# First output products and the W_out split placed inside the last attention head

## Chip, cores and metric

The kernel runs on one core of one Trainium2 chip (trn2). The metric is the device time of one launch, in microseconds. Engines: PE is TensorE, with PEld its weight loads; DVE is VectorE, ACT is ScalarE, POOL is GpSimd, and SP only issues DMAs here.

## What is computed

```python
def _L0_attn_ref(x, ...):
    qk = x @ W_qk + b_qk                      # 8 heads of 64, q and k interleaved
    v = x @ W_v + b_v
    attn = softmax(q @ k.T * scale)
    o = attn @ v
    y = layernorm(o @ W_out + b_out) * ln_gamma + ln_beta
    return (y + x) * RSQRT2
def _L0_ffn_ref(x, ...):                      # x_prev: x moved by one row
    r = sigmoid((mu_r * x + (1 - mu_r) * x_prev) @ W_r.T)
    k = (mu_k * x + (1 - mu_k) * x_prev) @ W_k.T
    return r * (square(relu(k)) @ W_v.T)
x = x + _L0_attn_ref(layernorm(x))            # x: 8 batches, 1024 rows, 512 columns, float32
x = x + _L0_ffn_ref(layernorm(x))
```

## The kernel before

Every float32 product is made as three products of split operands: each operand is a rounded part (hi) and a remainder (lo), and lo·hi, hi·lo and hi·hi are summed, so one 128x512 output of depth 512 is 12 matmuls (L1453 to L1457). The kernel has two passes, each a block of five engine programs; a block ends when all engines have reached its end.

**The attention pass** (L54) takes the 8 batches one after the other and the 8 heads of each in turn. PE's order is written out by hand: a head makes its scores (L790) while the row maxima of the next head are found (L765, DVE L418). ACT takes the exponents (L617), POOL adds the eight tiles of exponents into `acc` (L314), PE multiplies them with v in two halves (L806: tiles 0 to 3, later 4 to 7), and `sum_rows` (L819) sums `acc` with a product of ones once POOL's seventh add is done. The last head has a program of its own on PE (`final_head`, L1017). DVE inverts its sums (L557) and multiplies (L560), ACT and POOL split the result into hi and lo (L612, L332), and SP stores both halves to scratch in HBM (L242). SP's queue of a head (`head`, L249) is: row of maxima, copies of q and k, sums, store of the head two back, inverse sums of the head before (`spread_inv`, L233). In the last batch head 5 also begins with the loads of W_out and W_r into `stage` (L257, L258).

**The mix pass** (L1048) goes over 16 chunks of 512 rows in software-pipelined steps: step g makes the first half of chunk g (o·W_out as y, layer norm, residual, second layer norm, transposes, the two mixes) and the second half of chunk g-1 (products with W_k, W_r and W_v). `over_steps` (L1157) runs step 0, which has no second half, then seven turns of a loop of two steps, then steps 15 and 16. Ahead of step 0 ACT makes the hi part of W_out (L1392) and DVE the lo part (L1299). Step 0 on PE: it waits for the split and for both loads of o (L1470, L1472), makes four y products with the transposes of W_r, W_k and W_v (L1448, four 128x128 transposes for each of 12 units) between them, waits, and transposes the normalised rows (L1507). ACT turns each unit into hi (L1382), DVE into lo (L1238). DVE's chain of step 0: add the bias and take statistics of y (L1254, L1256), aggregate (L1260), the residual (L1265, L1269, L1272; POOL has added beta to the scaled x, L1220), aggregate and scales of the next chunk (L1243 to L1250), wait for POOL's root (L1224), normalise (L1354), then for k: mix (L1289), lo part (L1295), then mix for r. In step 1 the third y product waits until DVE has stored the first one (L1477), and that store stands behind step 0's mixes in DVE's queue. ACT gives a mix its first term (L1385) and the hi part (L1390). SP's queue begins with the loads of o (L1181), the three spread vectors, mu_k and mu_r, W_k, W_v and x; one semaphore counts the five small ones, and DVE waits for all five (L1302).

W_out, W_k, o, x and b_out of the mix pass lie in areas of their own; `spare` and `stage` are the two areas that both passes use.

## Time and profile before

| | us |
|---|---|
| median of 3 runs | 2707.29 |
| lowest and highest run | 2705.14, 7025.78 |
| profiled execution, its own time | 2705.34 |
| its span in the profile | 2703.6 |
| first instruction of the mix pass | 1928.6 |

The profiled execution's time is 1.7 us more than its span. Times of the trace are counted from the start of the span. In a row of the timeline the first figure is the start and the second how long the group (x count) lasts; the brackets hold the engine's idle time ahead of it and what ended that.

### The profile page before, as it was taken

To read this page: it belongs to the slowest core of one execution; us is meant where nothing else is said; L and a number is where in the kernel's file an instruction comes from. 1 tells how busy PE (TensorE), PEld (TensorE's weight loads), DVE (VectorE), ACT (ScalarE), POOL (GpSimd) and SP (SyncE) were. 2 spreads that over 40 slices of the span, in tenths; PEclk is the share of its full clock that TensorE was granted. 3 is DMA by queue.
4 is the path that set the end of the run, shared out by engine and by line. 5 is a ranking of instruction groups with operands and counts; after the bars stand their busy time and mean duration, and the time that the engine had idled before them with its cause. 6 is when DMAs were issued, how large, how long until landed. Compare 5 with 4: busy or idle time off the path is not lost. (4 is left out here: it accounts for less than half of the span.)

```text
span 2703.6 us, 31999 instructions
## 1 busy us (share of the span) xinstructions
PE 2619.8 (97%) x11376; PEld 1792.9 (66%) x11376; DVE 1630.6 (60%) x2679; ACT 1300.5 (48%) x1833; POOL 1521.1 (56%) x819
## 2 busy tenths in 40 slices
PE   7999999999999999999999999999579999999999
PEld 5665656666565666656666666665368888888887
DVE  6555465455545555554554565455377878788785
ACT  3355346345534534543453454354355555555554
POOL 3576577567657756765775676577423333333333
PEclk9999999999999999999999999999789999999999
DMA  3221122122112212211221221122412222222220
GB/s 97 63 52 48 36 79 55 40 71 55 44 40 75 56 40 71 56 43 47 71 53 40 71 60 40 40 52 79 147 67 105 81 105 81 100 83 95 90 78 32
DMA packets 108410, 178.32 MB, mean 66 GB/s; under 512 B 22401, under 2 KB 22913, under 8 KB 108289
## 3 DMA queue, kind: packets, MB, share of 16 engines
q1 hardware_dynamic: 108288, 176.75, 22.8%
q8 instruction: 71, 1.16, 0.2%
q14 instruction: 51, 0.41, 0.0%
HBM read 92.02 MB, written 50.59 MB: 53 GB/s over the span
## 5 line engine op out<-in xcount | busy, mean ns | idle before, releaser
L324 POOL TENSOR_TENSOR acc<-acc,probs 128x1024 f32<-128x1024 f32 x384 | 914.1, 2380 | 356.7 <-ACT probs L623 332.0
L418 DVE TENSOR_REDUCE half_max<-ps_max 128x1 f32<-128x512 f32 x1024 | 684.7, 686 | 409.4 <-PE ps_max L782 401.0
L623 ACT ACTIVATE probs<-ps_st 128x1024 f32<-128x1024 f32 x512 | 521.9, 1023 | 746.7 <-PE ps_st L803 744.4
L814 PE MATMUL ps_o<-probs,v 128*64 128x512 f32 x2048 | 467.7, 598 | 0.0
L802 PE MATMUL ps_st<-qA,kA 128*128 128x512 f32 x1024 | 413.0, 403 | 5.0 <-DMA qB<-max_row 2.4
L782 PE MATMUL ps_max<-kA,qA 128*128 128x512 f32 x1024 | 399.3, 414 | 11.1 <-DVE kA L404 7.6
L803 PE MATMUL ps_st<-qB,kB 65*128 65x512 f32 x1024 | 405.5, 396 | 0.0
L814 PEld LDWEIGHTS ps_o<-probs,v 128*64 128x64 f32 x2048 | 135.7, 136 | 261.8 <-issue 246.2
L782 PEld LDWEIGHTS ps_max<-kA,qA 128*128 128x128 f32 x1024 | 187.9, 188 | 139.8 <-issue 43.3
L802 PEld LDWEIGHTS ps_st<-qA,kA 128*128 128x128 f32 x1024 | 193.5, 189 | 90.5 <-DVE qB L406 26.8
L320 POOL TENSOR_TENSOR acc<-probs 128x1024 f32<-128x1024 f32 x64 | 153.2, 2394 | 159.0 <-ACT probs L623 158.8
L404 DVE SCALAR_TENSOR_TENSOR kA<-ps_misc,bqk,kA 64x512 fp32r<-64x512 f32 x127 | 96.0, 756 | 228.2 <-ACT qA L592 228.2
L803 PEld LDWEIGHTS ps_st<-qB,kB 65*128 65x128 f32 x1024 | 193.7, 189 | 40.1
L741 PE MATMUL ps_misc<-xT_hi,wqk_lo 128*128 128x512 f32 x508 | 202.4, 398 | 5.0 <-DVE wqk_lo L451 5.0
L741 PE MATMUL ps_misc<-xT_hi,wqk_hi 128*128 128x512 f32 x508 | 202.0, 398 | 0.0
L741 PE MATMUL ps_misc<-xT_lo,wqk_hi 128*128 128x512 f32 x508 | 201.9, 398 | 0.0
L335 POOL TENSOR_TENSOR oT<-oT,spare 128x512 fp32r<-128x512 f32 x64 | 82.8, 1294 | 135.6 <-ACT spare L615 135.6
L411 DVE TENSOR_TENSOR v<-ps_misc,bv 128x512 f32<-128x512 f32 x60 | 41.5, 691 | 171.0 <-PE ps_misc L750 171.0
L1456 PE MATMUL bank<-mix_wout_hi,o_lo 128*128 128x512 f32 x256 | 103.0, 402 | 22.3 <-DMA o_lo<-o_lo_scratch 19.1
L591 ACT ACTIVATE kA<-ps_misc,bqk 64x512 fp32r<-64x512 f32 x127 | 86.6, 682 | 78.8 <-PE ps_misc L741 77.2
L1215 POOL TENSOR_TENSOR rstd_y<-mv_y,eps 128x4 f32<-128x4 f32 x16 | 3.2, 202 | 205.6 <-DVE mv_y L1260 205.6
L741 PEld LDWEIGHTS ps_misc<-xT_hi,wqk_lo 128*128 128x128 f32 x508 | 96.1, 189 | 30.8 <-DVE qB L406 5.9
(174 smaller groups left out, 4552.8 us busy)
## 6 DMA issues: line engine op xcount, KB each, us to landing
stage<-in_L_attn_x_dram SPq DMA_DIRECT2D x32, 512.0 KB, 6.0
qA<-qA SPq DMA_DIRECT2D x128, 128.0 KB, 2.3
kB<-kA SPq DMA_DIRECT2D x128, 128.0 KB, 2.4
o_hi_scratch<-spare SPq DMA_DIRECT2D x128, 128.0 KB, 2.3
o_lo_scratch<-oT SPq DMA_DIRECT2D x128, 128.0 KB, 2.4
o_hi<-o_hi_scratch SPq DMA_DIRECT2D x16, 1024.0 KB, 5.5
o_lo<-o_lo_scratch SPq DMA_DIRECT2D x16, 1024.0 KB, 7.7
xc<-in_L_attn_x_dram SPq DMA_DIRECT2D x16, 1024.0 KB, 5.2
```

The lines of the kernel that those rows point to most:

```text
L320: pool.tensor_tensor(acc[:, :], probs[:, 0, :], probs[:, 1, :], ALU.add).then_inc(acc_done, 1)
L324: pool.tensor_tensor(acc[:, :], acc[:, :], probs[:, j, :], ALU.add).then_inc(acc_done, 1)
L404: dve.scalar_tensor_tensor(kA[i][0:DH, cols], ps[DH:P, :], bqk[DH:P, hd:hd + 1], f32(kA[i][DH:P, cols]), ALU.add, ALU.subtract).then_inc(k ...
L418: dve.tensor_reduce(half_max[:, r, kh:kh + 1], ps_max[(j + 1) % 2][:, :], AX_X, ALU.max).then_inc(max_done, 1)
L591: act.activation(kA[i][DH:P, cols], ps[DH:P, :], ACT.Identity, bias=bqk[DH:P, hd:hd + 1])
L623: act.activation(probs[:, j, :], ps_st[j % 2][:, :], ACT.Exp).then_inc(exp_done, 1)
L741: ins = pe.matmul(ps[:, :], w[:, kc, h % HEADS, :, :].rearrange("p s d -> p (s d)"), xt[:, kc, cols], start=(n == 0), stop=(n == 11))
L782: pe.matmul(ps_max[(j + 1) % 2][:, :], qA[h % 2][:, r * P:(r + 1) * P], kA[h % 2][:, kh * HALF:(kh + 1) * HALF], start=True, stop=True).th ...
L802: pe.matmul(ps_st[j % 2][:, cols], kA[h % 2][:, tile], qA[h % 2][:, cols], start=True, stop=False)
L803: ins = pe.matmul(ps_st[j % 2][:, cols], kB[h % 2][:, tile], qB[h % 2][:, cols], start=False, stop=True)
L814: ins = pe.matmul(ps_o[half * DH:(half + 1) * DH, :], v[:, j, hd * DH:(hd + 1) * DH], probs[:, j, half * HALF:(half + 1) * HALF], start=(j ...
L1456: ins = pe.matmul(out, a[:, kc, a_cols], b[:, kc, b_cols], start=(i == 0), stop=(i == len(prods) - 1))
```

## The change

Areas that lay apart are shared: W_out's split takes the place of W_v's, o of chunk 0 that of x transposed (hi), the split of W_k that of x transposed (lo), x of the chunks that of the normalised rows, b_out that of b_v. y now lies in `stage`. In the last batch SP loads W_out and b_out in head 2, W_r in head 4, x of chunk 0 in head 5 and o of chunk 0 at the end of head 6. ACT splits W_out, a quarter in each of heads 3 to 6, between exponents 4 and 5; DVE makes the four lo quarters in head 7. PE makes the y products 0 and 1 of chunk 0 after the last scores and ahead of the second half of the product with v, and 2 and 3 behind the sums; DVE stores them. ACT scales x of chunk 0 at its end. In the mix pass step 0 is a `begin` of each engine: the 12 units are turned without the y products, in a new order around the layer norm, and the loads have an order of their own with four semaphores. Steps 1 to 16 keep their order.

```diff
+class Shared:
...
+        self.wout_hi, self.wout_lo = self.wv_hi, self.wv_lo
+        o_area = self.xT_hi[:, :, :].rearrange("p k n -> p (k n)")
+        self.o_hi = o_area[:, 0:KC * HALF].rearrange("p (k n) -> p k n", k=KC)
+        self.o_lo = o_area[:, KC * HALF:2 * KC * HALF].rearrange("p (k n) -> p k n", k=KC)
+        k_area = self.xT_lo[:, :, :].rearrange("p k n -> p (k n)")
+        self.wk_hi = k_area[:, 0:KC * C].rearrange("p (k n) -> p k n", k=KC)
+        self.wk_lo = k_area[:, KC * C:2 * KC * C].rearrange("p (k n) -> p k n", k=KC)
+        self.bo = self.bv
+        self.xc = self.xhat[:, :, :]
...
+                    if h == 2 and last:
+                        load_out_weights()
+                    if h == 4 and last:
+                        sp.dma_start(stage[:, 1], w_r.rearrange("(k p) n -> p k n", p=P)).then_inc(sh.wr_in, 16)
                     if h == 5 and last:
...
-                        sp.dma_start(stage[:, 0], w_out.rearrange("(k p) n -> p k n", p=P)).then_inc(pass2_in, 16)
-                        sp.dma_start(stage[:, 1], w_r.rearrange("(k p) n -> p k n", p=P)).then_inc(pass2_in, 16)
+                        load_first_x()
...
+                    if h == HEADS - 2 and last:
+                        load_first_o()
+
+                def load_out_weights():
+
+                    sp.wait_ge(xhat_done, 8 * B)
+                    sp.dma_start(stage[:, 0], w_out.rearrange("(k p) n -> p k n", p=P)).then_inc(sh.wo_in, 16)
+                    sp.wait_ge(v_stored, 8 * B)
+                    sp.dma_start(sh.bo[:, :], spread_rows(b_out)).then_inc(sh.bo_in, 16)
+
+                def load_first_o():
+
+                    sp.wait_ge(qk_done, 16 * B)
+                    sp.wait_ge(oT_free[0], 16 + 64 * (HEADS // 2))
+                    sp.wait_ge(oT_free[1], 16 + 64 * (HEADS // 2))
+                    sp.dma_start(f32(sh.o_hi), chunks_of(o_hi_scratch)[0]).then_inc(sh.o_in, 16)
+                    sp.dma_start(f32(sh.o_lo), chunks_of(o_lo_scratch)[0]).then_inc(sh.o_in, 16)
+
+                def load_first_x():
+
+                    sp.wait_ge(xhatT_done, 8 * B)
+                    sp.dma_start(sh.xc, x.rearrange("b (c t p) n -> (b c) p t n", c=2, p=P)[0]).then_inc(sh.x_in, 16)
 
...
+                def final_head(b, h):
+                    dve.wait_ge(v_done, 8 * B)
+                    for kc in range(KC):
+                        dve.wait_ge(sh.wo_hi_done, kc + 1)
+                        dve.tensor_tensor(sh.wout_lo[:, kc, :], stage[:, 0, kc, :], f32(sh.wout_hi[:, kc, :]),
+                                          ALU.subtract).then_inc(sh.wo_lo_done, 1)
+                        if kc == 1:
+                            invert_sums(b, h - 1)
+                    residual_scales()
+                    dve.wait_ge(sh.bo_in, 16)
+                    for t in range(2):
+                        store_y(t)
+                    dve.wait_ge(sum_done, 8 * B)
+                    dve.reciprocal(acc[:, 0:HALF], ps_max[1][:, :]).then_inc(recip_done, 1)
+                    dve.wait_ge(recip_done, 8 * B)
+                    dve.wait_ge(oT_free[1], 16 + 256 * B - 64)
+                    dve.tensor_tensor(oT[1][:, :], ps_o[:, :], acc[:, 0:HALF], ALU.mult).then_inc(o_last, 1)
+                    for t in range(2, 4):
+                        store_y(t)
+
...
+                def store_y(t):
+                    if t == 0:
+                        dve.wait_ge(sh.wo_lo_done, KC)
+                    dve.wait_ge(sh.y_done, t + 1)
+                    dve.tensor_tensor(y[:, t, :], first_y_bank(t), sh.bo[:, :], ALU.add).then_inc(sh.y_stored, 1)
+                    dve.wait_ge(sh.y_stored, t + 1)
+                    dve.bn_stats(sh.bn6[:, t, :], y[:, t, :]).then_inc(sh.bn_step, 1)
...
-                    exponent(b, h, 2, TT)
+                    exponent(b, h, 2, 5)
+                    if last and 3 <= h < 3 + KC:
+                        split_w_out(h - 3)
+                    exponent(b, h, 5, TT)
+
+                def split_w_out(kc):
+                    act.wait_ge(sh.wo_in, 16)
+                    act.wait_ge(v_done, 8 * B)
+                    act.activation(sh.wout_hi[:, kc, :], stage[:, 0, kc, :], ACT.Copy).then_inc(sh.wo_hi_done, 1)
+
+                def scale_first_x(t):
+                    act.wait_ge(sh.x_in, 16)
+                    act.wait_ge(sh.xs_done, 1)
+                    act.activation(sh.xc[:, t, :], sh.xc[:, t, :], ACT.Identity, scale=sh.xs[:, t, 0:1],
+                                   bias=sh.xs[:, t, 1:2]).then_inc(sh.res_act, 1)
...
+                for t in range(KC):
+                    scale_first_x(t)
...
+                    pe.wait_ge(sh.o_in, 32)
+                    pe.wait_ge(sh.wo_lo_done, KC)
+                    free_of_qk(b, h, 1)
+                    first_y(0)
+                    pe.wait_ge(max_row_done, 8 * b + h + 1)
+                    first_y(1)
                     p_at_v(b, h, 4)
                     pe.wait_ge(sum_copied, 8 * b + h)
                     sum_rows(b, h, 8 * b + h + 1)
+                    first_y(2)
+                    first_y(3)
+
+                def first_y(t):
+                    split_product(pe, first_y_bank(t), sh.o_hi, sh.o_lo, sh.wout_hi, sh.wout_lo,
+                                  slice(t * P, (t + 1) * P), slice(0, C), sh.y_done)
 
...
+        hi = {n: sb(f"mix_w{n}_hi", [P, KC, C], F32R) for n in "rv"}
+        lo = {n: sb(f"mix_w{n}_lo", [P, KC, C], F32R) for n in "rv"}
+        hi["out"], lo["out"], hi["k"], lo["k"] = sh.wout_hi, sh.wout_lo, sh.wk_hi, sh.wk_lo
...
+            return bank[(2, 3, 4, 5, 6, 7, 2, 3, 6, 7, 4, 5)[u]][:, :]
...
-                load_o(0)
-                for dst, src in ((bo, b_out), (gam, gamma), (bet, beta)):
-                    sp.dma_start(dst[:, :], spread(src)).then_inc(w_in["small"], 16)
-                for dst, src in ((mu["k"], mu_k), (mu["r"], mu_r)):
-                    sp.dma_start(dst[:, :], src.rearrange("(k p) -> p k", p=P),
-                                 allow_slow_non_contiguous=True).then_inc(w_in["small"], 16)
-                load_weight("k", w_k)
-                load_weight("v", w_v)
-                load_x(0)
+                def begin():
+                    sp.dma_start(gam[:, :], spread_rows(gamma)).then_inc(ln_in, 16)
+                    sp.dma_start(bet[:, :], spread_rows(beta)).then_inc(ln_in, 16)
+                    sp.dma_start(raw["k"], w_k.rearrange("(k p) n -> p k n", p=P)).then_inc(wk_in, 16)
+                    for dst, src in ((mu["k"], mu_k), (mu["r"], mu_r)):
+                        sp.dma_start(dst[:, :], src.rearrange("(k p) -> p k", p=P),
+                                     allow_slow_non_contiguous=True).then_inc(mu_in, 16)
+                    sp.dma_start(raw["v"], w_v.rearrange("(k p) n -> p k n", p=P)).then_inc(wv_in, 16)
+                    load_o(1)
+                    sp.wait_ge(x2_done, 4)
+                    load_x(1)
...
+                def begin():
+                    aggregate(mv_y, bn_y)
+                    dve.memset(lnT[:, :, 0:1], 0.0).then_inc(out_done, 16)
+                    dve.wait_ge(out_done, 16)
+                    dve.memset(lnT[:, :, 0:1], 0.0).then_inc(prev_done, 1)
+                    for u in range(0, 2):
+                        weight_lo(u)
+                    dve.wait_ge(ln_in, 32)
+                    dve.tensor_scalar(gam[:, :], gam[:, :], RSQRT2, None, ALU.mult).then_inc(ln_set, 1)
+                    dve.tensor_scalar(bet[:, :], bet[:, :], RSQRT2, None, ALU.mult).then_inc(ln_set, 1)
+                    dve.wait_ge(rstd_y_done, 1)
+                    dve.wait_ge(ln_set, 2)
+                    for t in range(NT):
+                        residual(0, 0, t)
+                    dve.wait_ge(bn2_step, 4)
+                    aggregate(mv_2, bn_2)
+                    residual_scales(1)
+                    dve.wait_ge(mu_in, 32)
+                    for n in "kr":
+                        dve.tensor_scalar(mu1[n][:, :], mu[n][:, :], -1.0, 1.0, ALU.mult, ALU.add).then_inc(mu_set, 1)
+                    for u in range(2, 4):
+                        weight_lo(u)
+                    dve.wait_ge(rstd_2_done, 1)
+                    normalise(0, 0)
+                    for u in range(4, 8):
+                        weight_lo(u)
+                    mix(0, "k")
+                    mix_lo(0, "k")
+                    for u in range(8, 10):
+                        weight_lo(u)
+                    mix(0, "r")
+                    for u in range(10, 12):
+                        weight_lo(u)
...
+                def begin():
+                    for u in range(0, 8):
+                        weight_hi(u)
+                    for t in range(NT):
+                        store_lnT(0, t)
+                    act.wait_ge(lnT_done, 4)
+                    act.wait_ge(mu_set, 2)
+                    for kc in range(KC):
+                        mix_before(0, "k", kc)
+                    for kc in range(KC):
+                        mix_hi(0, "k", kc)
+                    for u in range(8, 10):
+                        weight_hi(u)
+                    for kc in range(KC):
+                        act.wait_ge(m_lo_done["k"], kc + 1)
+                        mix_before(0, "r", kc)
+                    for u in range(10, 12):
+                        weight_hi(u)
+                    for kc in range(KC):
+                        mix_hi(0, "r", kc)
...
-                    if u >= 6:
-                        pe.wait_ge(w_lo_done, u - 5)
+                    if u in (6, 7, 8, 9):
+                        pe.wait_ge(w_lo_done, u - 5 if u < 8 else u - 3)
+                    if u >= 10:
+                        pe.wait_ge(lnT_done, u - 7)
...
+                def begin():
+                    for u in range(0, 8):
+                        turn_weight(u)
+                    for t in range(NT):
+                        pe.wait_ge(ln2_done, t + 1)
+                        if t >= 2:
+                            pe.wait_ge(w_lo_done, t + 1)
+                        turn_ln2(t)
+                    for u in range(8, 12):
+                        turn_weight(u)
```

## Rows read from the trace of the kernel before

**Rows 1.** The page, share of the span that each engine is busy.
```profile
PE 2619.8 (97%) x11376; PEld 1792.9 (66%) x11376; DVE 1630.6 (60%) x2679; ACT 1300.5 (48%) x1833; POOL 1521.1 (56%) x819
```
**Rows 2.** Timeline of PE, from the last head to step 1 of the mix pass.
```profile
1907.36 3.65 PE L814 MATMUL ps_o<-probs,v 128*64 128x512 f32 x16
...
1915.86 1.97 PE L824 MATMUL ps_max<-acc,ones 128*64 128x512 f32 x4 [4.84 <-POOL acc L324]
...
1936.93 0.77 PE L1456 MATMUL bank<-mix_wout_hi,o_lo 128*128 128x512 f32 x1 [19.10 <-DMA o_lo<-o_lo_scratch]
...
1972.67 3.67 PE L1507 MATMUL bank<-ident,y 128*128 128x128 f32 x16 [17.26 <-DVE y L1354]
...
1976.00 0.78 PE L1456 MATMUL bank<-mix_wout_hi,o_lo 128*128 128x512 f32 x1
...
1986.22 0.79 PE L1456 MATMUL bank<-mix_wout_hi,o_lo 128*128 128x512 f32 x1 [3.21 <-DVE y L1254]
```
**Rows 3.** Chain that ended last: a y product once PE had been busy a while.
```profile
1942.79 2.77 PE bank L1456 x12
```
**Rows 4.** Windows: busy time (count) of PE, PEld, DVE, ACT, POOL; granted clock; DMA share, GB/s.
```profile
1914.00:1916.00 2.00, 0.14 (x2) 0.18 (x4) 0.00 (x0) 0.00 (x0) 2.00 (x2) 0.50 0.00 0
...
1986.00:1988.00 2.00, 1.78 (x4) 1.49 (x5) 1.93 (x4) 1.97 (x3) 0.00 (x0) 0.50 0.00 0
```
**Rows 5.** Timelines of ACT, POOL and DVE in the last heads.
```profile
1835.64 1.03 ACT L623 ACTIVATE probs<-ps_st 128x1024 f32<-128x1024 f32 x1 [4.63 <-PE ps_st L803]
...
1900.86 14.85 POOL L324 TENSOR_TENSOR acc<-acc,probs 128x1024 f32<-128x1024 f32 x6
...
1898.08 0.34 DVE L428 RECIPROCAL inv_sq<-sums_sq 32x32 f32<-32x32 f32 x1 [7.79 <-DMA sums_sq<-inv_cols]
1917.87 3.36 DVE L557 RECIPROCAL xhat<-ps_max 128x512 f32<-128x512 f32 x1 [19.44 <-PE ps_max L824]
```
**Rows 6.** Timeline of SP's queue, then the page's DMA issues (KB each, median us to landing).
```profile
1879.75 1.11 SPq L239 DMA_DIRECT2D inv_cols<-inv_scratch  x2
...
1928.64 0.40 SPq L1175 DMA_DIRECT2D o_hi<-o_hi_scratch  x1
...
o_lo<-o_lo_scratch SPq DMA_DIRECT2D x16, 1024.0 KB, 7.7
...
out_dram<-gate SPq DMA_DIRECT2D x64, 256.0 KB, 2.0
...
gam<-in_L_attn_ln_gamma_dram SPq DMA_DIRECT2D x1, 256.0 KB, 8.0
```
**Rows 7.** Timelines of DVE, POOL and ACT in step 0 of the mix pass.
```profile
1930.59 2.29 DVE L1299 TENSOR_TENSOR mix_wout_lo<-stage,mix_wout_hi 128x2048 fp32r<-128x2048 f32 x1 [8.64 <-ACT mix_wout_hi L1392]
1940.48 0.43 DVE L1303 TENSOR_SCALAR gam<-gam 128x512 f32<-128x512 f32 x1 [7.05 <-DMA mu_r<-in_L_ffn_mu_r_dram]
...
1958.37 1.73 DVE L1269 SCALAR_TENSOR_TENSOR x<-y,rstd_y,xc 128x512 f32<-128x512 f32 x1 [1.45 <-POOL xc L1220]
...
1967.16 0.75 DVE L1269 SCALAR_TENSOR_TENSOR x<-y,rstd_y,xc 128x512 f32<-128x512 f32 x1
1967.95 0.69 DVE L1272 BATCH_NORM_STATS2 bn6b<-x 128x6 f32<-128x512 f32 x1
1968.56 1.27 DVE L1238 TENSOR_TENSOR mix_wv_lo<-bank,mix_wv_hi 128x512 fp32r<-128x512 f32 x2
...
1972.07 1.91 DVE L1354 TENSOR_SCALAR y<-x,mv,rstd 128x512 f32<-128x512 f32 x4 [1.40 <-POOL rstd L1224]
...
1977.77 2.74 DVE L1289 SCALAR_TENSOR_TENSOR stage<-lnT,mu_k,stage 128x512 f32<-128x512 f32 x4 [2.59 <-ACT stage L1385]
1980.42 2.49 DVE L1295 TENSOR_TENSOR mk_lo<-stage,mk_hi 128x512 fp32r<-128x512 f32 x4
...
1957.07 5.83 POOL L1220 TENSOR_TENSOR xc<-xc,bet 128x512 f32<-128x512 f32 x4 [0.94 <-ACT xc L1402]
...
1977.02 2.57 ACT L1385 ACTIVATE stage<-lnT,mu_k 128x512 f32<-128x512 f32 x4
```

More of the change, by code:

```diff
@@ L714, in head @@
                     else:
-                        plain_head(b, h, not (last and place == 7))
+                        plain_head(b, h, not (last and place == 7), last)
                 head(0, 0, False)
@@ L1325, in step @@
                         aggregate(mv_y, bn_y)
-                    if not second:
-                        for u in range(6, 8):
-                            weight_lo(u)
                     if second:
@@ L1337, in step @@
                             activation_lo(f, t + 1)
-                    if not second:
-                        for u in range(8, 10):
-                            weight_lo(u)
                     more = first and not (isinstance(g, int) and g == CHUNKS - 1)
@@ L1373, in step @@
                         gated(f, 3)
[L1375 removed]
+                over_steps(dve, begin, step)
             @block.scalar
```

229 lines of the change are left out of this document (113 added, 116 removed).

## The prediction

> **What bounds the kernel now.** I read the page first: PE is busy for 97% of the span, every other engine for 60% or less [rows 1]. So nothing is gained by making another engine faster inside the long stretches; what can be gained is time in which PE stands still. The slices of the page show two dents, both at the seam of the two passes, so I went to PE's timeline there [rows 2]. It shows four stops: 4.84 us ahead of the sums of the last head (for POOL's adds), 19.10 us ahead of the first y product (for o), 17.26 us ahead of the transposes of the normalised rows (for DVE), and 3.21 us ahead of the third y product of step 1 (for DVE's store of the first). From that product at 1986.22 on PE has no stop worth naming, and steps 1 to 16 are unchanged. So the time is read from one event: when the third y product of step 1 starts. All that the change does is to move that start, and I follow it forward through the new order.
>
> **The last head, up to the end of the first pass.**
> PE: after the last scores at 1907.36 come y products 0 and 1. One takes 2.77 us at full clock [rows 3], so 5.54. The second half of the product with v takes 3.65 [rows 2] and ends at 1916.55. Before, it ended at 1911.0 and PE then waited for POOL until 1915.86. So 4.8 of the 5.5 us lie in a stop that was there anyway.
> Before, the sums took 1.97 us with the granted clock at 0.50, the lower level of 1.2 GHz, because PE had stopped [rows 2, 4]. Now PE has worked until then, and I take half, 1.0 us.
> POOL: its six adds start at 1900.86 and take 14.85 [rows 5], so end at 1915.71. DVE's lo quarters read two SBUF areas, as L1269 does; that line takes 1.73 us beside POOL's adds and 0.75 without [rows 7]. The four quarters cost 0.57 us each (2.29 over four, rows 7). The first two stand at the head's start, where POOL still waits for an exponent. The other two stand behind DVE's reciprocal, which waits for the sums to arrive until 1898.08 [rows 5], and fall among POOL's adds. Bounds of the delay on POOL: 0, and 2.3 for all four. I take 1.2, two quarters: POOL ends at 1916.9, the sums at 1917.9, against 1917.83 before. Net +0.1 (bounds -0.3 and +1.2).
> On this the Trainium skill speaks against the change (SBUF — State Buffer, section "Who interferes with whom"): a DVE instruction with two SBUF inputs and a POOL instruction exclude each other for its whole length. The 1.73 against 0.75 of the rows agrees. By that rule, with every quarter in POOL's way, the sum would be 1.1 us more; with no exclusion 0.4 less.
> Y products 2 and 3 come behind the sums and run under the tail of the pass (reciprocal 3.36, rows 5, then the multiplication, the split and the stores), which lasts 10.8 us from 1917.83 to the mix pass's first instruction at 1928.64 [rows 6]. They need 5.54; DVE's stores of them, two instructions of about 0.69 each (rows 7), fit too. Cost 0; without that cover it would be 5.5.
> ACT: a quarter of W_out per head in heads 3 to 6, 0.62 us or so (hi of the same size, bounded by L1385's 0.64, rows 7). ACT stands idle 4.63 us two exponents later, waiting for PE [rows 5]. I take 0; without the cover, 4 x 0.64 = 2.6 in all. Scaling x (four of the same size) falls after the last exponent, where ACT waits for POOL: 0.
> SP: o's loads are issued behind the inverse sums of head 6, which end at 1880.99 [rows 6], and two loads land in 7.7 us, so at 1888.7, long before 1907.36. W_out, b_out, W_r and x are issued at the same place of heads 2, 4 and 5, where two loads of 1 MB stood in head 5 before. Cost 0.
> So the mix pass starts at 1928.7.
>
> **Begin of the mix pass, counted on from 1928.64.**
> The gamma and beta loads now go first. Bounds of a landing: 2.0 us (a quiet 256 KB store) and 8.0 (behind both loads of o) [rows 6]. Beta is second, issued about 0.6 later; I take 3.2 after the start, near the low end, because nothing is ahead of them: 1931.8. Scaling gamma and beta: 2 x 0.43 [rows 7], so 1932.7. By then POOL's first root and the aggregation of y are done.
> POOL's first add to the end of the last residual statistics took 1957.07 to 1967.95 + 0.69 = 1968.64, or 11.57 us [rows 7], with the same instructions: 1944.3.
> From there to the first normalisation it took 3.43 us, of which 1.40 was the wait for POOL's root. Now the aggregation comes first and the scales and a pair of lo units (1.27) lie in that wait. DVE's own work is 3.43 - 1.40 = 2.03, plus some 0.2 for the two mu: 2.2, so 1946.5.
> Normalisation to the end of k's lo part took 1972.07 to 1982.91, or 10.84: 1957.3. Four lo units (2.5) now lie in it; before, one pair lay there with 2.59 idle behind it [rows 7], so they fit.
> Then to the third y product of step 1 it took 1982.91 to 1986.22, or 3.31. Two pairs of lo units more stand there now, 2 x 1.27: 5.85, so 1963.15.
> ACT has the hi of units 8 to 11 between its mixes: from the start of the k mix, 2.57 for first terms [rows 7], about as much for hi, for r's first terms and 2 x 1.1 for units; all ends before DVE needs it.
> Is PE ready? Transposes 3.67, units 8 to 11 as long again at the lower clock, and two y products, which with the lower clock in part took 1976.00 to 1983.01: from 1947.1 that is 1961.5. W_k, behind 0.5 MB, lands within the 7.7 of rows 6, so units 4 to 7 are turned by 1941. O of chunk 1 is behind 4.5 MB in all; at 3.9 us per MB (7.7 for two) that is 1946. Neither is late.
> PE then stops for some 2 us where it stopped 3.21. Before, it ran at 0.50 after that stop [rows 4]; I take the same.
>
> **Sum.** 1986.22 - 1963.15 = 23.1 us gained, 0.1 lost in the last head: 23.0. The profiled execution took 2705.34, so 2682.3 on its scale. The median is 1.95 above that execution and the lowest run 0.2 below; I put the forecast at 2683. What goes is the split of W_out, the wait for o and the four y products on the path; what comes back is the wait for gamma and beta and the pairs of lo units between the mixes. What is late next: DVE, through the whole of the begin.
>
> **Rivals.**
> A. Gamma and beta land late, as the 8.0 us of rows 6 say, because a spread load is slow by itself and not for its place in the queue. For: no spread load is seen in an empty queue. Against: all three landed at about the time that o ahead of them needed. Then 4.8 later: 2687.5.
> B. The shorter stop of step 1 leaves PE at 2.4 GHz. For: the stop shrinks from 3.2 to about 2. Against: PE may reach y products 0 and 1 at full clock and so wait longer. Two products at half clock would be 11.1 instead of 5.5; I take half of the difference, 2.8: 2680.
> C. The last heads lengthen: all four quarters in POOL's way (+1.1) and ACT's quarters of W_out not hidden (+2.6). For: POOL's adds and PE are within 1 us of each other. Against: ACT's idle time. 2686.5.
> D. The wait for o now stands ahead of the product with v, and all of the last head is queued behind it. Each microsecond after 1907.36 at which o arrives is lost. If o came only at 1936.93, as now, PE would add 5.54 + 3.65 + 1.97 and the tail 10.8: the mix pass would start at 1958.9, 30.3 late, and the kernel at 2712.5, slower than before. It decides from an arrival at about 1930.4, 49 us after the issue, against 7.7 measured. For: it is one queue with stores and copies; against: nothing large is ahead of it. This is also the case that the products do not fit in the stop.
>
> **How the numbers follow.** Chances: forecast 0.60 (its own range 2680 to 2686), A 0.13, B 0.10, C 0.12, D 0.05. The range reaches over A, B and C and the bounds of the landing: 2678 to 2691. Two per cent, about what a measurement of this kernel can tell from no change, is 54 us. More than that would need the whole seam to vanish (faster, 0.01) or D twice over (slower, 0.01); within it 0.98.
>
> **What would show it.** Right: y products 0 and 1 at about 1907.4 with no stop ahead; sums at about 1917; mix pass start at 1928.7; POOL's first add near 1932.7; first normalisation near 1946.5; third y product of step 1 near 1963; and from there to the end the same length as before. Wrong: a DMA as releaser ahead of the last head's y products (D), gamma's scaling released by a DMA after 1935 (A), a clock of 1.00 after step 1's stop (B), or a mix pass that starts after 1930 (C).

## The result and the profile after

| | before | changed |
|---|---|---|
| median, us | 2706.5 (6 runs) | 2693.47 (6 runs) |
| lowest, highest of the changed kernel | | 2692.67, 2694.69 |
| ratio, 95% interval | | 0.9954, 0.994 to 0.9967 |
| profiled execution, its span | 2705.34, 2703.6 | 2694.69, 2692.9 |

One execution of the kernel before took 7025.78 us and is left out of the ratio. The change gains 13 us, half a per cent: far less than 2%, but the interval is clear of no change. The forecast was 2683.0 with a range up to 2691, so the kernel came out 10.5 us slower than forecast and 2.5 beyond the range. On the profiled scale (2680.6 forecast for the span, 2692.9 measured) 12.3 us are to be found.

The page of the changed kernel, share of the span that each engine is busy (before: [rows 1]):

```profile
PE 2628.6 (98%) x11376; PEld 1796.5 (67%) x11376; DVE 1637.3 (61%) x2682; ACT 1301.7 (48%) x1836; POOL 1524.2 (57%) x819
```

PE has the same 11376 matmuls and is busy 8.8 us longer, in a span that is 10.7 us shorter. That is the first sign that not only stops have changed. I read the seam of the two passes next. This is PE's timeline in the changed kernel (before: [rows 2]); the y products are L104 now, the product with v L943, the sums L953:

```profile
1909.02 0.39 PE L932 MATMUL ps_st<-qB,kB 65*128 65x512 f32 x1
1909.25 0.39 PE L104 MATMUL ps_misc<-wv_hi,xT_hi 128*128 128x512 f32 x1
...
1914.79 3.65 PE L943 MATMUL ps_o<-probs,v 128*64 128x512 f32 x16
1919.09 1.08 PE L953 MATMUL ps_max<-acc,ones 128*64 128x512 f32 x4 [0.64 <-POOL acc L404]
1920.10 0.50 PE L104 MATMUL ps_st<-wv_hi,xT_hi 128*128 128x512 f32 x1
...
1931.03 3.60 PE L1619 MATMUL bank<-ident,stage 128*128 128x128 f32 x16 [5.19 <-PEq L252]
...
1969.03 0.80 PE L104 MATMUL bank<-wv_hi,xT_hi 128*128 128x512 f32 x1 [4.23 <-DVE stage L1389]
```

The order is the one forecast. The first y product follows the last scores with nothing between them: no DMA released it, so o was there. PE's stop for POOL has shrunk from 4.84 to 0.64 us, and the sums take 1.08 at full clock where they took 1.97. Products 2 and 3 run behind the sums, and the third y product of step 1 has moved from 1986.22 to 1969.03. That is 17.2 us where 23.1 were forecast: 5.9 are missing up to here. The rest, 6.5, is missing behind it: from this product to the end of the span it takes 723.9 us, and before it took 717.4.

**Up to the third y product.** DVE's timeline in the changed kernel (before: [rows 5, 7]) has the first 5.9:

```profile
1900.31 1.21 DVE L620 TENSOR_TENSOR wv_lo<-stage,wv_hi 128x512 fp32r<-128x512 f32 x2
1901.45 2.35 DVE L638 TENSOR_SCALAR xs<-ln_stats 128x4 f32<-128x4 f32 x1
...
1904.11 2.22 DVE L644 TENSOR_SCALAR xs<-xs 128x4 f32<-128x4 f32 x1
...
1937.41 0.43 DVE L1446 TENSOR_SCALAR gam<-gam 128x512 f32<-128x512 f32 x1 [3.10 <-DMA bet<-in_L_attn_ln_beta_dram]
...
1949.60 0.69 DVE L1407 BATCH_NORM_STATS2 bn6b<-x 128x6 f32<-128x512 f32 x1
...
1952.49 1.90 DVE L1435 TENSOR_SCALAR stage<-x,mv,rstd 128x512 f32<-128x512 f32 x4
...
1960.84 2.49 DVE L1430 TENSOR_TENSOR mk_lo<-stage,mk_hi 128x512 fp32r<-128x512 f32 x4
```

POOL's timeline, for the same places:

```profile
1900.28 3.50 POOL L400 TENSOR_TENSOR acc<-probs 128x1024 f32<-128x1024 f32 x1 [0.72 <-ACT probs L736]
1903.92 15.02 POOL L404 TENSOR_TENSOR acc<-acc,probs 128x1024 f32<-128x1024 f32 x6
...
1938.26 6.29 POOL L1355 TENSOR_TENSOR xhat<-xhat,bet 128x512 f32<-128x512 f32 x4 [5.41 <-DVE bet L1447]
```

And the chain that ended last, where the mix pass begins: what it waits for is the second of the two loads.

```profile
1930.98 0.36 SPq L1311
...
1931.39 6.00 DMA bet<-in_L_attn_ln_beta_dram
...
1937.41 0.43 DVE gam L1446
```

Step by step, forecast against measured:

| step | forecast | measured | late by |
|---|---|---|---|
| start of the mix pass | 1928.7 | 1930.98 | 2.3 |
| from there to POOL's first add | 4.0 | 7.28 | 3.3 |
| POOL's first add to the last residual statistics | 11.57 | 12.03 | 0.5 |
| to the first normalisation | 2.2 | 2.2 | 0 |
| to the end of k's lo part | 10.84 | 10.84 | 0 |
| to the third y product of step 1 | 5.85 | 5.7 | -0.2 |

**From the third y product on.** PE has no new stop there. The lines of PE by form from 1990 to 2670, well inside the loop, show what is different: the products themselves (columns: count, busy us, mean ns of one).

```profile
L104 PE MATMUL bank<-mk_hi,xT_lo 128*128 128x512 f32 x480 | 150.2, 389 | 0.0
L104 PE MATMUL bank<-wv_hi,xT_hi 128*128 128x512 f32 x448 | 140.2, 389 | 0.0
L104 PE MATMUL bank<-mix_wv_hi,act_lo 128*128 128x512 f32 x240 | 96.4, 402 | 0.0
...
L104 PE MATMUL bank<-mix_wr_lo,mr_hi 128*128 128x512 f32 x242 | 95.9, 396 | 0.0
```

The same view of the kernel before, from 1990 to 2670 as well:

```profile
L1456 PE MATMUL bank<-mk_hi,mix_wk_lo 128*128 128x512 f32 x246 | 95.7, 389 | 0.0
...
L1456 PE MATMUL bank<-mix_wv_hi,act_lo 128*128 128x512 f32 x240 | 94.8, 395 | 0.0
...
L1456 PE MATMUL bank<-mix_wr_lo,mr_hi 128*128 128x512 f32 x240 | 93.4, 389 | 0.0
```

The k products (mk) and the y products are at 389 ns as before. The r products (mix_wr) went from 389 to 396 and the v products (mix_wv) from 395 to 402 or from 389 to 396. The granted clock is 1.00 in both stretches. Since matmuls overlap, the distance between starts says more than the duration: 0.234 us instead of 0.227 for r and v. A step has 96 of them, so 0.7 us; the records give 45.99 us for a step against 45.51, 0.48 more, because the transposes behind the v products follow each other at 0.104 instead of 0.109 and one pause of 0.09 in a step is gone. I worked these distances out from the starts of the single matmuls.

Nothing of those products was edited. What the change moved is where their operands lie. Before, all large areas of the mix pass had the same start modulo 256; now the small tensors of the residual (`mean_x`, `xs`, `bn6b`, 160 bytes of a partition) lie ahead of them. Start addresses in a partition, modulo 256 bytes (the remainder when the address is divided by 256), from the two programs:

```
                      before   changed
splits of W_r, W_v      128        32
mk, mr, act             128       128
W_k's split             128       128   (now in x transposed, lo)
W_out's split, o        128       128   (now in W_v's split and x transposed, hi)
```

In the mix pass the products that slowed are those whose weights and moving operand lie 96 bytes apart modulo 256, and only those. That was an observation on one kernel; the experiments are to say whether it is the cause.

The change moved areas of the first pass too. W_v's split stays at 128 there, x transposed goes from 160 to 128, and W_qk's split from 128 to 32. So the v products went from 32 bytes apart to 0, and the q and k products from 32 to 96. From 300 to 1700 us the mean duration of the hi·hi product of v (`wv_hi,xT_hi`) fell from 396 to 390 ns, and that of q and k (`xT_hi,wqk_hi`) rose from 396 to 398. The two nearly cancel: a batch takes 235.5 us in both kernels.

### The profile page after: what moved, and what is told of

The parts are those of the page before. It is cut to its first block and busy times, and to the rows that moved or that the text cites. A ratio compares the mean times of both kernels' runs of the same rounds, so it can differ in the third digit from the quotient of the medians.

```text
span 2692.9 us, 32011 instructions
## 1 busy us (share of the span) xinstructions
PE 2628.6 (98%) x11376; PEld 1796.5 (67%) x11376; DVE 1637.3 (61%) x2682; ACT 1301.7 (48%) x1836; POOL 1524.2 (57%) x819
## 5 line engine op out<-in xcount | busy, mean ns | idle before, releaser
L943 PE MATMUL ps_o<-probs,v 128*64 128x512 f32 x2048 | 469.2, 600 | 0.0
L943 PEld LDWEIGHTS ps_o<-probs,v 128*64 128x64 f32 x2048 | 136.0, 137 | 263.0 <-issue 248.1
L400 POOL TENSOR_TENSOR acc<-probs 128x1024 f32<-128x1024 f32 x64 | 154.2, 2410 | 158.9 <-ACT probs L736 158.7
L104 PE MATMUL bank<-mk_hi,xT_lo 128*128 128x512 f32 x512 | 160.2, 389 | 0.0
L104 PE MATMUL bank<-wv_hi,xT_hi 128*128 128x512 f32 x480 | 151.6, 392 | 4.2 <-DVE stage L1389 4.2
```

Of the source, the lines that this page charges most:

```text
L104: ins = pe.matmul(out, a[:, kc, a_cols], b[:, kc, b_cols], start=(i == 0), stop=(i == len(prods) - 1))
L400: pool.tensor_tensor(acc[:, :], probs[:, 0, :], probs[:, 1, :], ALU.add).then_inc(acc_done, 1)
L943: ins = pe.matmul(ps_o[half * DH:(half + 1) * DH, :], v[:, j, hd * DH:(hd + 1) * DH], probs[:, j, half * HALF:(half + 1) * HALF], start=(j ...
```

## The experiments

Two questions: is the pace in the loop set by placement, and what makes the seam 5.9 us later than forecast? The rivals for the first were an absolute place (a multiple of 128 bytes), the distance between the two operands, and something else in the change, such as the new loads. All kernels below compute the whole output. The kernel before was timed beside each group: 2707.5 beside e1 to e4, 2705.24 beside e5 to e8, 2706.53 beside e9 to e12. The ratios take that into account, the medians do not, and the interval of a ratio is 3 to 4 us to either side (2.4 for e9). So differences of 1 to 3 us between two changed kernels are not shown by their times; they are read from the traces, one profiled execution of each.

**Unused tensors ahead of the operands.** Three kernels differ from the changed one only in two unused tensors of the sizes given (floats of a partition):

```diff
+        sb("pad0", [P, n0])
         hi = {n: sb(f"mix_w{n}_hi", [P, KC, C], F32R) for n in "rv"}
...
+        sb("pad1", [P, n1])
         m_hi = {n: sb(f"m{n}_hi", [P, KC, CHUNK], F32R) for n in "kr"}
```

e1 (24, 8) puts W_r and W_v at 128 and mk, mr, act at 0.

> The changed kernel with two unused pads in the mix pass (96 and 32 bytes per partition), so that the hi and lo areas of W_r and W_v start at a multiple of 128 bytes again, as they did before the change; in the changed kernel they start 32 bytes behind one. Theory placement: a product whose moving operand starts off that multiple runs at 0.234 us from start to start instead of 0.227. Expected: r and v products back at 0.227, a step of the loop at 45.5 us instead of 46.0, and the kernel 6 to 7 us faster than the changed one, 2686.5. Rival: the pace hangs on something else that the change did (other areas shared, other banks, other DMA traffic in a step): products stay at 0.234 and the time at 2693.

Measured: 2698.17 (ratio to the kernel before 0.9967, 0.9955 to 0.9979), a step of 46.19: slower still. All of r, v and k now ran at 0.232 to 0.234. The theory of a multiple of 128 bytes fell: every operand was on one, and those of r, v and k lay 128 apart.

e2 (8, 24) puts W_r and W_v at 64 and mk, mr, act at 0.

> As the one before, but with pads that put the areas of W_r and W_v 64 bytes behind a multiple of 128. If only a multiple of 64 matters: 0.227 and 2686.5. If a multiple of 128 is needed (the first pass, whose q and k areas now lie 64 bytes behind one, still runs at 0.234, which speaks for this): 0.234 and 2693. If the placement does not matter: 0.234 too, and the run with 128 tells.

Measured: 2692.32 (0.9945, 0.9931 to 0.9959), a step of 45.84. Here k, 128 apart, is at 0.233; r and v, 64 apart, lie between 0.226 and 0.232. With e1, it is the products whose two operands differ modulo 256 that are slow or in between, whatever they start on. So the next pair was chosen to separate the distance from the place.

e5 (24, 40) puts everything at 128.

> In the run with pads of 96 and 32 bytes k's products slowed too, whose moving area (the mix for k) had moved by 128 bytes; in all traces so far only products with both operands 128 bytes behind a multiple of 256 ran at 0.227. Here the pads of the mix pass are 96 and 160 bytes, so that the areas of W_r and W_v and all areas of the mixes and of the activation lie there. Theory (both operands must lie at 128 modulo 256, or both at the same distance): all products of the mix pass at 0.227, a step at 45.5 us, the kernel at 2686.5. Rival (the pace has another cause than placement): r and v stay at 0.234, a step at 46.0 or more, 2693 or more.

Measured: 2685.72 (0.9927, 0.9911 to 0.9944), 7.7 us under the changed kernel (7.3 by the ratios). The lines by form, from 1990 to 2670, to hold against those above:

```profile
L104 PE MATMUL bank<-mk_hi,xT_lo 128*128 128x512 f32 x480 | 150.2, 389 | 0.0
...
L104 PE MATMUL bank<-mix_wr_lo,mr_hi 128*128 128x512 f32 x251 | 97.6, 389 | 0.0
...
L104 PE MATMUL bank<-mix_wv_hi,act_lo 128*128 128x512 f32 x243 | 96.0, 395 | 0.0
```

r is back at 389 and v at 395, a step takes 45.5, and from the third y product to the end it takes 715.9 us instead of 723.9: 8.0 less, with nothing edited but two unused tensors.

e6 (56, 40) puts W_r, W_v, mk, mr and act at 0 and leaves W_k at 128.

> Pads of 224 and 160 bytes: both operands of the r and v products lie at 0 modulo 256, k's moving operand too, while k's stationary one stays at 128. If the same distance is what counts: r and v at 0.227, k at 0.234, a step near 45.75, 2689.5. If the absolute place at 128 counts: all three at 0.232 to 0.234, a step near 46.2, 2696 as in the run with pads of 96 and 32.

Measured: 2689.02 (0.9944, 0.9928 to 0.9961), a step of 45.67. Lines by form:

```profile
L104 PE MATMUL bank<-mk_hi,xT_lo 128*128 128x512 f32 x480 | 153.2, 395 | 0.0
...
L104 PE MATMUL bank<-mix_wr_hi,mr_lo 128*128 128x512 f32 x250 | 97.5, 390 | 0.0
```

r and v are fast at another absolute place, and k, whose operands are now 128 apart, is slow for the first time in a kernel where r and v are not. So the distance counts.

**The kernel before, with no part of the change.** This is the test that leaves the change out altogether.

e9 moves all areas of the mix pass 32 bytes on:

```diff
+        sb("pad0", [P, 8])
         hi = {n: sb(f"mix_w{n}_hi", [P, KC, C], F32R) for n in NAMES}
```

> The kernel before, with one unused pad of 32 bytes ahead of all areas of the mix pass: both operands of every product move together, from 128 to 160 modulo 256. Theory (the distance of the two operands' areas modulo 256 sets the pace): all products stay at 0.227, the kernel at 2705. Rival (the place itself must be 128, or 0): all four kinds of product at 0.234, 16 x 192 x 0.007 = 21 us more, 2726.

Measured: 2706.87 against 2706.53 (1.0003, 0.9994 to 1.0012). Nothing changes where both operands move together.

e10 has a second pad behind the weights, so that only they are moved modulo 256:

```diff
+        sb("pad0", [P, 8])
         hi = {n: sb(f"mix_w{n}_hi", [P, KC, C], F32R) for n in NAMES}
...
+        sb("pad1", [P, 56])
         gam = sb("gam", [P, C])
```

> The kernel before, with the pad of 32 bytes ahead of the weight areas and one of 224 behind them, so that only the weights move by 32 bytes and o, the mixes and the activation keep their place modulo 256. Nothing of the change is in it. Theory: every product has operands 32 bytes apart and runs at 0.234, a step 192 x 0.007 = 1.3 us longer, the kernel at 2726. Rival (the slower pace in the changed kernel comes from its other edits): 2705.

Measured: 2722.74 (1.0061, 1.0047 to 1.0075), 16.2 us slower than the kernel before, with a step of 46.54. Lines by form:

```profile
L1458 PE MATMUL bank<-mk_hi,mix_wk_hi 128*128 128x512 f32 x240 | 95.0, 396 | 0.0
...
L1458 PE MATMUL bank<-mix_wr_lo,mr_hi 128*128 128x512 f32 x240 | 94.8, 395 | 0.0
```

All four kinds of product are slow, 192 in a step instead of 96, and the step is 1.03 us longer instead of 0.48. From the third y product of step 1 to the end it takes 732.4 us against 716.4 in e9, 16.0 more, with the lower clock lasting 3.4 us behind step 1's stop in both. The loss in the loop thus needs nothing of the change but a shift between weights and moving operands.

**The first pass.** If distance decides, its products might gain too: the starts of the scores, the maxima and the q and k products are 0.232 to 0.234 apart on the mean in the kernels so far. e7 pads the pass so that all its large areas lie at 128:

```diff
+        sb("pad2", [P, 24])
         wqk_hi = sb("wqk_hi", [P, KC, HEADS, 2, DH], F32R)
...
         bqk = sb("bqk", [P, HEADS])
+        sb("pad3", [P, 56])
```

> The changed kernel with two pads in the first pass alone (96 bytes ahead of the split of W_qk, 224 behind b_qk), so that every matrix area of that pass lies at 128 modulo 256. If placement sets the pace there too: 0.234 becomes 0.227 for 1,024 row products, 2,048 score products and 1,524 q and k products, 4,596 x 0.007 = 32 us less at most, 2661. If the pace of 0.234 in that pass comes from its order (changing shapes, waits, weight loads of 65 rows): 0 to 5 us less, 2688 to 2693.

Measured: 2689.65 (0.9946, 0.9929 to 0.9963), 3.8 under the changed kernel by the medians, 2.2 by the ratios, so the times alone do not show a gain. The trace does: a batch takes 234.9 us instead of 235.5, and the last row maxima come 5.4 us earlier. The mean distances of starts, pauses left out, say where that is: the q and k products went from between 0.232 and 0.234 down to 0.230 to 0.231, the maxima from 0.233 to 0.231, and the scores stayed at 0.232 to 0.235. So equal places are not enough for full pace there. What holds the scores at 0.234 is not found.

**The seam.** e3 loads gamma and beta in head 4 of the last batch, into two quarters of `spare` that are free, and lets DVE scale them from there:

```diff
+    sp.dma_start(spare[:, 2, :], spread_rows(gamma)).then_inc(sh.ln_in, 16)
+    sp.dma_start(spare[:, 3, :], spread_rows(beta)).then_inc(sh.ln_in, 16)
...
-    sp.dma_start(gam[:, :], spread_rows(gamma)).then_inc(ln_in, 16)
-    sp.dma_start(bet[:, :], spread_rows(beta)).then_inc(ln_in, 16)
```

> The changed kernel, but gamma and beta are loaded in the last batch's head 4 into the two unused quarters of the spare area, and DVE scales them from there. Theory: the landing of beta (6.0 us, 3.3 more than forecast) holds all of the mix pass's begin, so DVE starts on them right behind the second pair of hi and lo, at about 3.3 us after the pass start instead of 6.4: the kernel 3 to 4 us faster, 2690. Rival: another chain (POOL's root, the turning of W_r, or DVE with POOL for the port) is as late, and less than 1 us is gained.

Measured: 2691.8 (0.9942, 0.9928 to 0.9956). Its PE timeline:

```profile
1931.37 3.47 PE L1620 MATMUL bank<-ident,stage 128*128 128x128 f32 x16 [5.18 <-PEq L253]
...
1966.18 0.79 PE L105 MATMUL bank<-wv_hi,xT_hi 128*128 128x512 f32 x1 [4.43 <-DVE stage L1390]
```

From the start of the pass to the third y product it takes 34.8 us instead of 38.0: the wait for the landing was worth 3.2, as the table of steps says. The medians show 1.7 of it and the ratios all of it, and neither can tell 1.7 from 3.2. In the profiled execution part is lost again behind the product: after step 1's stop the clock stays at 0.50 for 6.8 us in this profile and for 3.4 in that of the changed kernel, and the time to the end is 725.3 instead of 723.9.

e4 leaves the two loads where they are but lets SP issue W_k only once they have landed:

```diff
+    sp.wait_ge(ln_in, 32)
     sp.dma_start(raw["k"], w_k...)
```

> The changed kernel, but SP waits for gamma and beta before it issues W_k and all that follows. It tells why beta took 6.0 us. If W_k's 1 MB, issued 0.5 us behind it, takes the DMA engines from it: beta lands within about 3.5 us, DVE starts 2.5 us earlier, and the kernel gains up to 2.5 us as long as the turning of W_k stays ahead of the transposes. If a spread load is slow by itself: beta stays near 6.0 us, W_k comes 5.5 us later, and the kernel is the same or up to 3 us slower.

Measured: 2692.66 (0.9947, 0.9933 to 0.996). The first two DMA issues of the begin in the changed kernel (KB each, us to landing):

```profile
gam<-in_L_attn_ln_gamma_dram SPq DMA_DIRECT2D x1, 256.0 KB, 4.6
bet<-in_L_attn_ln_beta_dram SPq DMA_DIRECT2D x1, 256.0 KB, 6.0
```

and the same two in e4:

```profile
gam<-in_L_attn_ln_gamma_dram SPq DMA_DIRECT2D x1, 256.0 KB, 3.6
bet<-in_L_attn_ln_beta_dram SPq DMA_DIRECT2D x1, 256.0 KB, 4.7
```

So 1.3 of beta's 6.0 us are the share of W_k and of the loads behind it, and 4.7 are its own with only gamma beside it: between the two outcomes that were expected. While they landed the DMA engines moved at most 177 GB/s in e4, and up to 410 with the 1 MB loads behind them. The third y product came 36.4 us after the start of the pass instead of 38.0. So a row spread over 128 partitions was slow to land with an otherwise quiet queue too. That is rival A's reason, with 6.0 us where it had 8.0.

e11 undoes what stands between POOL's adds: the inverse of the sums goes behind all four lo quarters and the scales, which so stand at the head's start.

```diff
-                        if kc == 1:
-                            invert_sums(b, h - 1)
                     residual_scales()
+                    invert_sums(b, h - 1)
                     dve.wait_ge(sh.bo_in, 16)
```

> The changed kernel; DVE makes all four lo quarters and the residual scales at the start of the last head, ahead of the inverse of the sums instead of around it. Theory: the quarters and scales behind the inverse hold POOL (its first add took 3.50 us instead of 2.39) and the sums start 0.64 us late for it; here that add is back at 2.4 and PE does not wait for POOL ahead of the sums. The mix pass starts at most 0.6 us earlier, less what POOL's last add of head 6 loses at the start of the head. Rival: POOL's longer add has another cause and stays.

Measured: 2694.4 (0.9956, 0.9943 to 0.997), the same time as the changed kernel. DVE's timeline:

```profile
1891.25 6.13 DVE L620 TENSOR_TENSOR wv_lo<-stage,wv_hi 128x512 fp32r<-128x512 f32 x4
1897.30 0.16 DVE L637 TENSOR_SCALAR xs<-ln_stats 128x4 f32<-128x4 f32 x1
```

and POOL's:

```profile
1900.01 2.38 POOL L400 TENSOR_TENSOR acc<-probs 128x1024 f32<-128x1024 f32 x1 [0.62 <-ACT probs L735]
1902.53 15.00 POOL L404 TENSOR_TENSOR acc<-acc,probs 128x1024 f32<-128x1024 f32 x6
```

POOL's first add is back from 3.50 to 2.38, and the scale takes 0.16 us instead of 2.35. From the last row maxima to the start of the mix pass it takes 38.7 us instead of 39.2, so the quarters and scales among POOL's adds cost 0.5 us in these two executions. The medians can't show that.

e12 puts y products 0 and 1 behind the sums, that is, it takes them out of the stop, and DVE's stores of them behind its multiplication:

```diff
-                    for t in range(2):
-                        store_y(t)
...
-                    for t in range(2, 4):
+                    for t in range(4):
                         store_y(t)
...
+                    p_at_v(b, h, 4)
+                    pe.wait_ge(sum_copied, 8 * b + h)
+                    sum_rows(b, h, 8 * b + h + 1)
                     pe.wait_ge(sh.o_in, 32)
                     pe.wait_ge(sh.wo_lo_done, KC)
...
                     pe.wait_ge(max_row_done, 8 * b + h + 1)
                     first_y(1)
-                    p_at_v(b, h, 4)
-                    pe.wait_ge(sum_copied, 8 * b + h)
-                    sum_rows(b, h, 8 * b + h + 1)
```

> The changed kernel, with y products 0 and 1 put back behind the sums of the last head, so that all four stand there, and DVE's stores of them behind the multiplication. It prices where the products were put. Theory (forecast): in their place they cost 0.7 us net, since they lie in PE's stop for POOL; behind the sums four of them last 11 us and end with the tail of 10.8, so the mix pass starts 0.5 to 1.5 us later than now: 2694.5. Rival: the products in front of the sums are on the path for their full 5.5 us, and moving them back starts the mix pass earlier by 2 us or more.

Measured: 2698.98 (0.9973, 0.9963 to 0.9983), 5.5 us slower than the changed kernel by the medians. Its PE timeline, and then DVE's:

```profile
1917.81 1.97 PE L951 MATMUL ps_max<-acc,ones 128*64 128x512 f32 x4 [5.99 <-POOL acc L404]
...
1933.77 1.94 PE L1617 MATMUL bank<-ident,stage 128*128 128x128 f32 x16 [1.78 <-PEq L252]
```

```profile
1932.03 0.69 DVE L648 TENSOR_TENSOR stage<-ps_st,bv 128x512 f32<-128x512 f32 x1 [1.30 <-PE ps_st L104]
```

The stop for POOL is back at 5.99 and the sums at 1.97 with the lower clock. From the last row maxima to the mix pass it takes 43.1 us, 3.9 more. I had expected most of the four products to fit under the tail of the pass, at a cost of 0.5 to 1.5 us; they do not fit, PE and DVE's stores now end the pass. So the place in POOL's stop is worth about 4 us, and it is used.

**Joined.** e8 has the pads of e5 and e7 and the early loads of e3.

> The pads of the two runs ahead (96 and 160 in the mix pass, 96 and 224 in the first) and the early load of gamma and beta together. If placement sets the pace in both passes and the gains add: 6.7 + 32 + 2 less than the changed kernel, 2653. If placement counts in the mix pass alone: 2685. If it counts nowhere: 2691.5.

Measured: 2679.88 (0.991, 0.9893 to 0.9926), 13.6 us under the changed kernel and 25.4 under the kernel before (2705.24 beside it): the fastest of all. The three gains measured alone, 7.7, 3.8 and 1.7, sum to 13.2. By the ratios they are 7.3, 2.2 and 3.2, and e8 has 11.9. They add up as far as these times can tell.

## Why the prediction missed

**The step that failed** is the one that was given a single sentence: from the third y product of step 1 on, steps 1 to 16 are unchanged, so only the start of that product moves. The instructions are unchanged; their operands' places are not. In the changed kernel W_r's and W_v's splits begin 160 bytes further on modulo 256 (at 32 instead of 128), so 96 bytes away from mr and act, and 96 products of each step take 0.234 us instead of 0.227. The prediction put this at nothing. It is 8.0 us from the third y product to the end, measured between the changed kernel and e5 with the same 3.4 us of lower clock after step 1's stop, and 16.0 for all 192, between e10 and e9. The prediction listed which areas are shared and didn't ask what that does to the rest. With the placement restored, the kernel takes 2685.72, inside the range of 2678 to 2691 and 2.7 above the forecast.

The other terms, in the order of the working:

- *The last head, net +0.1; measured +0.7.* The mix pass began 2.3 late, and two things make that. The first 1.6 lie ahead of the last head and are not of the change, as far as the traces show. In the profiled execution the granted clock fell to its lower level for 3.4 us in batch 0, in the midst of work (windows: busy time of each engine, granted clock, DMA share, GB/s):

```profile
261.00:263.00 2.00, 1.91 (x5) 0.67 (x6) 1.95 (x3) 1.02 (x1) 1.86 (x2) 0.73 0.13 29
263.00:265.00 2.00, 2.00 (x8) 0.71 (x6) 0.00 (x0) 0.00 (x0) 1.69 (x1) 0.50 0.36 131
```

  The same place in the kernel before, at full clock:

```profile
263.00:265.00 2.00, 2.00 (x12) 0.57 (x8) 0.00 (x0) 0.00 (x0) 1.42 (x1) 1.00 0.35 123
```

  But e10, which has nothing of the change, has the same stretch in the same place:

```profile
261.00:263.00 2.00, 1.91 (x6) 0.82 (x7) 1.46 (x3) 0.66 (x1) 1.86 (x2) 0.53 0.10 15
263.00:265.00 2.00, 2.00 (x8) 0.47 (x6) 0.00 (x0) 0.00 (x0) 1.17 (x1) 0.62 0.44 116
```

  and e6, which has the change, has it nowhere between 50 us and the last head. Most executions have it once there, at different places: e7 and e8 at 1200 us, e4 at 967, e1 at 1673. The execution of the kernel before on which the forecast was built is one of the two without it. A product with v of 16 matmuls took 5.22 us in it instead of 3.65: 1.6 us. The other 0.7 lie between the last row maxima and the mix pass, within the bounds of -0.3 and +1.2, and e11 gives 0.5 of them to DVE's work among POOL's adds. Rival C's price is thus partly paid, but its large term, ACT's quarters of W_out, did not come: the heads of the last batch up to the last row maxima take 192.7 us before and 192.8 after.
- *POOL and DVE in each other's way.* The prediction took 1.2 us for two lo quarters, and they cost POOL 1.1 (3.50 for a first add of 2.38). It passed over two scales of four columns: L638 took 2.35 us and ended with POOL's L400 at 1903.8, and L644 took 2.22 and ended with the first of POOL's six further adds at 1906.3; they take 0.16 and 0.17 in e11, where POOL was idle. DVE had 5.95 us to spare behind them, so here they cost nothing, but the size of these instructions said nothing of their time. The Trainium skill (SBUF — State Buffer, section "Who interferes with whom") names the form: a `tensor_scalar` can enter a two-port mode and then excludes POOL as an instruction with two inputs in SBUF does. By that rule these two wait until the POOL add that runs has ended, and the traces agree, 2.35 and 2.22 against 0.16 and 0.17.
- *Gamma and beta, 3.2 us after the start; measured 6.4 (1930.98 to 1937.4).* The mechanism was right, a wait for that landing at the head of DVE's chain, and the size was off by 3.3, within the bounds of 2.0 and 8.0. The prediction took a value near the landing of a contiguous store in a quiet queue. Rival A had the better reason, a spread load that is slow by itself: e4 shows 4.7 for the pair alone.
- *The residual, 11.57; measured 12.03.* POOL's four adds took 6.29 us instead of 5.83.
- *To the first normalisation 2.2, to k's lo part 10.84, to the third y product 5.85.* Measured 2.2, 10.84 and 5.7. Counting DVE's instructions in their new order, with the waits that go, was right to 0.2 us in 19.
- *PE ahead of step 1's stop.* The prediction let PE reach the stop some 2 us before its end; it stood for 4.23. Units 8 to 11 took 2.79 us instead of 3.67, and y products 0 and 1 took 5.7 from start to end instead of 7.0, at full clock. Units 4 to 7 were turned by 1944.3 and not by 1941, and o of chunk 1 landed at 1948.8 and not at 1946, W_k 8.7 us after its issue. None of this held the third y product, which waits for DVE.
- *The clock after step 1's stop.* It fell, so rival B did not come as told; what the prediction held against B, PE early and a longer stop, did. But the clock came back sooner; windows after, to hold against those of before [rows 4]:

```profile
1969.00:1971.00 2.00, 1.98 (x5) 1.59 (x6) 1.96 (x4) 1.99 (x3) 0.00 (x0) 0.50 0.00 0
1971.00:1973.00 2.00, 2.00 (x8) 1.63 (x7) 2.00 (x5) 1.78 (x3) 0.00 (x0) 0.75 0.00 0
```

  The lower level lasted 3.4 us in this profile and 6.8 before. The part behind the third y product lost 6.5 and not 8.0, so some 1.5 came back here. Over the kernels with the slow r and v products the time to the end is 723.9 and 724.1 with 3.4 us of it and 724.6 to 725.3 with 6.8. At full pace it is 715.9 (e5) and 716.4 (e9) against 716.6 (e8) and 717.4 (the kernel before). So the clock gives back 0.5 to 1.4 us between such pairs, and what makes the rest of the 1.5 is open.
- *Rival D, the wait for o.* It did not come: PE's timeline has no gap ahead of the first y product.

The sum on the profiled scale: 2.3 + 3.3 + 0.5 - 0.2 for the begin, 6.5 for the loop with its clock, 12.4 against the 12.3 to be found.

## What to carry to other kernels

A change that moves, adds or merges SBUF tensors can change the pace of matmuls that it does not touch: before forecasting "the rest is unchanged", list the start addresses of each product's weights and moving operand, before and after, and compare their distance modulo 256 bytes. When the trace after shows no new stop but a longer loop, compare the mean duration of each product by form; 7 ns in 390 was 8 us here. And a load that heads a pass, and is spread over partitions, belongs in the pass before it, where there is room: in e3 that brought the third y product 3.2 us nearer to the start of the pass. Before a difference of 1 or 2 us between two profiled executions is put down to an edit, look for a stretch of lower clock that only one of them has.

## What of the hardware was not expected

- **Placement sets a product's pace.** For a 128x512 product at the granted clock of 1.00 (the upper level, 2.4 GHz), in the mix pass, starts follow each other at 0.227 us where weights and moving operand have the same start modulo 256 bytes (128, 160 and 0 tried), at 0.232 to 0.235 where they are 96 apart (changed kernel), 32 (e10) or 128 (e1, e6), and at 0.226 to 0.232 at 64 (e2). What does it inside the chip isn't shown, and no other difference was tried. The Trainium skill (SBUF — State Buffer, section "Who interferes with whom") says that TensorE reads its moving operand and its weights through two independent ports and never waits on anyone. In these runs the place of the weights and that of the moving operand are not independent for the pace; the measurement decides.
- In the first pass equal places brought the q and k products from between 0.232 and 0.234 down to 0.230 to 0.231, and the scores stayed at 0.232 to 0.235 (e7). The v products fell from 0.233 to between 0.228 and 0.231 with the change itself, when their operands went from 32 bytes apart to 0. Why none of them gets to 0.227 throughout stays open.
- **A spread row is slow to load.** 256 KB for each of two, 3.6 and 4.7 us to landing in an otherwise quiet queue, against 2.0 for a store of the same size [rows 6] and 5.2 for a load of 1 MB that is not spread, in the same stretch of e4. Whether it is the spreading or the direction that costs, no run separates.
- **The granted clock fell in the midst of work**, for 3.4 us each time, between 50 us and the last head of 12 of the 14 profiled executions (twice in e9, once in the others), and in the kernel before and e6 not at all there. PE had been busy for 4.90 of the 6 us ahead in the changed kernel, and for 4.92 in the kernel before and 4.90 in e6 at the same place, where it did not fall. It costs some 1.6 us where it comes, an amount that stood in no step of the forecast.
